# Storing the half blocks of a weight matrix one by one, in rows of 5 KB of which 1 KB is padding

**Profile.** How to read it: one execution, slowest core, us unless ns; L and a number is a source line. 1 busy time by engine, 2 the same in 40 slices (tenths; PEclk the granted TensorE clock), 3 DMA queues, 4 the chain that set the end, 5 groups by cost and what they waited for, 6 DMA issues and landing times.

```text
span 250.9 us, 4589 instructions; the slowest of 8 cores (233.4 to 250.9 us)
## 1 busy us (share of the span) xinstructions
PE 230.9 (92%) x1579; PEld 221.8 (88%) x1579; DVE 163.5 (65%) x247; ACT 114.2 (46%) x215; POOL 125.5 (50%) x111
## 2 busy tenths in 40 slices
PE   7487995399998999999999999999999999999993
PEld 7477995298988999999999999999999999999992
DVE  1356999999978844864297345873486465863572
ACT  3355481475445444643263434733453525533533
POOL 2426899999777539353615625361815443310000
PEclk9889999588888888888888888888888888999999
DMA  5999800014740683077114461068015551152113
GB/s 92 315 210 329 284 13 0 1 43 147 195 185 3 178 249 117 3 188 257 62 44 94 152 259 42 1 191 307 6 46 156 135 217 42 24 188 84 44 42 125
DMA packets 13862, 31.78 MB, mean 127 GB/s; under 512 B 2064, under 2 KB 2064, under 8 KB 13840
## 3 DMA queue, kind: packets, MB, share of 16 engines
q1 hardware_dynamic: 10368, 20.98, 24.7%
q0 software_dynamic: 3328, 10.50, 16.0%
q10 hardware_dynamic: 144, 0.02, 0.0%
HBM read 23.09 MB, written 8.39 MB: 125 GB/s over the span
## 4 chain that ended last, share of the span: by engine, by line
PE 67%; POOL 7%; issue 6%; DMA 3%; DVE 1%; ACT 1%; POOLq 0%; ACTq 0%; DVEq 0%
PE acc_a L962 23%; PE acc_c L962 15%; PE acc_b L962 15%; PE z_ps L1067 8%; POOL m_raw L420 5%; DMA b_raw<-b_rows,rows 3%; PE z_ps L1074 3%; POOL s_sum L402 2%; PE acc_b L940 1%; PE acc_a L1047 1%; PE acc_c L1047 1%; POOL g_raw L334 1%; DVE m_quad L744 1%; DVE stack L791 0%; POOL g_raw L365 0%
## 5 line engine op out<-in xcount | busy, mean ns | idle before, releaser
L962 PE MATMUL acc_a<-m_lo,left_hi 128*128 128x256 f32 x184 | 39.6, 300 | 0.0
L760 DVE SCALAR_TENSOR_TENSOR b_now<-b_raw,b_now 64x1024 fp32r<-64x1024 f32 x16 | 25.1, 1570 | 12.8 <-ACT b_now L546 12.5
L962 PE MATMUL acc_c<-m_quad,left_hi 128*128 128x288 f32 (+1 forms) x128 | 29.2, 313 | 4.7 <-DVE m_quad L744 4.0
L962 PEld LDWEIGHTS acc_a<-m_lo,left_hi 128*128 128x128 f32 x184 | 31.6, 213 | 0.0
L546 ACT ACTIVATE b_now<-b_raw 128x1024 fp32r<-128x1024 f32 x16 | 18.4, 1153 | 27.4 <-PE z_ps L1074 24.0
L962 PE MATMUL acc_b<-m_lo,left_hi 128*128 128x256 f32 x136 | 29.4, 301 | 0.0
L334 POOL DMA_INDIRECT a_raw<-a_rows,rows x16 | 20.3, 1268 | 17.7 <-DVE m_quad L744 10.9
L962 PE MATMUL acc_c<-m_quad,left_lo 128*128 128x272 f32 (+1 forms) x128 | 28.1, 304 | 0.0
L962 PEld LDWEIGHTS acc_c<-m_quad,left_hi 128*128 128x128 f32 x128 | 22.7, 215 | 6.2 <-issue 5.5
L962 PE MATMUL acc_c<-m_lo,left_hi 128*128 128x256 f32 x128 | 27.8, 302 | 0.0
L962 PE MATMUL acc_a<-m_hi,left_hi 128*128 128x256 f32 x120 | 25.9, 300 | 0.0
(11 more groups left out here) (109 smaller groups left out, 555.8 us busy)
## 6 DMA issues: line engine op xcount, KB each, us to landing
x_in<-x SPq DMA_DIRECT2D x32, 256.0 KB
out<-z_out SPq DMA_DIRECT2D x31, 256.0 KB
m_raw<-wt SPq DMA_DIRECT2D x8, 512.0 KB, 11.0
a_raw<-a_rows,rows POOLq DMA_INDIRECT x16
g_raw<-w,rows POOLq DMA_INDIRECT x16
b_raw<-b_rows,rows POOLq DMA_INDIRECT x16, 5.9
out<-chain SPq DMA_DIRECT2D x1, 256.0 KB
ids<-tokens ACTq DMA_DIRECT2D x1, 17.0 KB, 3.4
```

The lines of the kernel that those rows point to most:

```text
L760: nc.vector.scalar_tensor_tensor(low, b_raw[P // 2:P, s, 0:O], b_raw[P // 2:P, s, O:O + 1], low, ALU.mult, ALU.subtract)\
L962: done = mm(cols, part[:, n % LEFT_RING, k, :], rhs, start=starts and k == 0 and part is left_hi and side is hi, stop=k == KH - 1 and part ...
```

**Timings so far.**

| | us |
|---|---|
| median of 3 runs | 239.54 |
| lowest, highest | 238.24, 240.81 |
| span of the profiled execution, slowest core (core 2) | 250.9 |
| span of the profiled execution, fastest core (core 1) | 233.4 |
| PE busy in that span of 250.9 | 230.9 (92%) |
| DVE, ACT, POOL busy | 163.5, 114.2, 125.5 |

**Task.**

```python
def _L0_cond_ref(x, subjects, weights):          # x (128, 128, 1024), 8 subjects, weights (8, 128, 128)
    w = weights[subjects]
    return jnp.einsum('bct,bcd->bdt', x, w)

def _L1_cond_ref(x, W, A, Bm, scalings, adapter_idx):   # W (1024, 1024), rank 16, 8 adapters
    H = jnp.einsum('btd,od->bto', x, W)
    xa = jnp.einsum('btd,brd->btr', x, A[adapter_idx])
    delta = jnp.einsum('btr,bor->bto', xa, Bm[adapter_idx])
    return H + delta * scalings[adapter_idx][:, None, None]

x = x + _L0_cond_ref(x, itok_B_0_7, L0_cond_weights)
x = x + _L1_cond_ref(x, L1_cond_W, L1_cond_A, L1_cond_Bm, L1_cond_scalings, itok_B_0_6)
```

**Modification.** In DRAM the weights were an array wt of (2, 2, 128, 4, 512): for each block, a row of 8 KB for each partition, with both halves (4 KB each) in it. A load of a half read 128 pieces of 4 KB that lay 8 KB apart. Now the array is (2, 2, 2, 128, 1280): each half block has rows of its own, of 4 KB of data and 1 KB of zeros, so a load reads 128 pieces of 4 KB that lie 5 KB apart. The padding isn't read. The host array grows from 4 MB to 5 MB; all else, the order of the loads too, is as it was.

```diff
+PITCH = 256

 def cond_resid_kernel(nc, x, tokens, w0, wt, a_rows, b_rows, out):
-    HALF = wt.shape[-1]
+    HALF = BANK

             def load_m(name, h):
                 i, j = int(name[1]) - 1, int(name[2]) - 1
-                sp.dma_start(m_block(name, h), wt[i, j, :, h * HK:(h + 1) * HK, :]).then_inc(m_landed[name][h], 16)
+                sp.dma_start(m_block(name, h), wt[i, j, h, :, 0:HK * HALF].rearrange("p (k c) -> p k c", k=HK)).then_inc(m_landed[name][h], 16)

-    wt = np.ascontiguousarray(W.reshape(2, O // 2, 2, KT // 2, P).transpose(2, 0, 4, 3, 1)[:, ::-1])
+    wt = np.zeros((2, 2, 2, P, KT // 4 * (O // 2) + PITCH), W.dtype)
+    wt[..., :KT // 4 * (O // 2)] = W.reshape(2, O // 2, 2, 2, KT // 4, P).transpose(2, 0, 3, 5, 4, 1)[:, ::-1]\
+        .reshape(2, 2, 2, P, KT // 4 * (O // 2))
```

**After the run.** Run time went down by 0.66%.

| | before | after |
|---|---|---|
| median of 16 runs each, us | 239.07 | 237.49 |
| lowest, us | 238.01 | 236.41 |
| ratio of after to before, 95% interval | | 0.9934 [0.9907, 0.9960] |
| spans of the eight cores in the trace, us | 233.8 to 237.0 | 233.1 to 234.9 |
| their mean granted TensorE clock | 0.960 to 0.971 | 0.967 to 0.978 |

The change makes the kernel 0.66% faster, 1.58 us between the medians. The forecast was 239.0 us with a range of 236.6 to 241.0 us. Medians are of all runs, while the ratios leave out runs in a slower state, in which some cores fall behind, and for the same reason the trace of the kernel before that is used for comparisons is a second one, in which all eight cores had nearly the same clock.

What follows compares the result with a forecast made beforehand. The prediction took the start to be bound by DMA engines 91 to 105% busy from 4 to 28 us, and the rest by TensorE. It summed 239.5 - 0.5 = 239.0 us, with a range of 236.6 to 241.0 us.

Steps and rivals of the forecast that it cites:

- The change acts only on the start: Start of the kernel: only the first traffic's arrival shifts, passed on at most one to one; afterwards TensorE sets the pace.
- The rates speak for little of that: Loads at the start: little sign that rows 8 KB apart read slowly, with 381 GB/s from 16 to 20 us.
- The slow stretch from 4 to 8 us: Loads at 226 GB/s; at the next stretch's 346 GB/s, bytes come 1.4 us sooner; about a third counted, 0.5 us.
- Slower by 1.2 us: Weight loads at the start: pieces straddle more DRAM boundaries, 4.2 MB take about a tenth longer, giving 240.7 us.
- within 1% had 0.71: Whole kernel time: chance 0.71 of within 1%, beside 0.20 for faster and 0.09 for slower by over 1%.

**Why the prediction was right in direction and range, and what was mis-sized.**

**Where the time came from.** The main cause is that the pieces of the weights are read faster from the new layout. By the packets in the traces, one 4 KB piece of the weights took 239 ns before and 219 ns after (means of the 1,024 pieces of each of the eight cores; 366 and 261 ns for those that started in the first 8 us), while a 2 KB piece of x in the same 32 us took 102 and 101 ns. The last piece landed at 25.1 us before and 22.8 us after. The forecast expected less, 0.5 us, because a high rate on one core spoke against slow reading; that core turned out to be the faster of two that share a sum.

In the first 8 us two neighbouring cores together read 276 GB/s before (mean of four pairs) and 365 GB/s after. The first cast of weights starts at 8.5 us before and 6.9 us after (means of the eight cores), GpSimd's last difference of blocks, called T, at 50.1 and 48.8 us, and the spans are 235.7 and 234.2 us. So 1.3 of the 1.5 us in the spans is there at 50 us already, on an engine whose instructions take the same time in both traces (2,949 and 2,961 ns by the median on core 0). From the last T to the end it is 185.6 us before and 185.4 us after, so that the rise of TensorE's mean granted clock (0.960 to 0.971 before, 0.967 to 0.978 after) brings nothing of note behind the start.

The lead isn't gained in the first 8 us alone. At 12 us a core had read 2.6 MB in all with either layout. From 12 to 16 us the mean rate of a core was 199 GB/s before and 311 GB/s after, and at 20 us it had read 4.5 MB before and 5.1 MB after.

**What shows it.** Four other layouts of the same bytes, each run in the full kernel, with means over the eight cores from one trace each (12 KB on another chip, its ratio to the kernel before there):

| rows | ratio to before, 95% | one piece, ns | first cast, us | last T, us | mean span, us |
|---|---|---|---|---|---|
| both halves in 8 KB (before) | 1 | 239 | 8.5 | 50.1 | 235.7 |
| one by one, 5 KB (the change) | 0.9934 [0.9907, 0.9960] | 219 | 6.9 | 48.8 | 234.2 |
| one by one, 4 KB, no padding | 0.9945 [0.9912, 0.9978] | 215 | 6.9 | 48.7 | 233.7 |
| both halves in 9 KB | 0.9934 [0.9899, 0.9970] | 220 | 7.1 | 49.4 | 234.6 |
| one by one, 12 KB | 0.9950 [0.9904, 0.9996] | 222 | 7.1 | 49.2 | 235.0 |
| one by one, 8 KB | 1.0147 [1.0107, 1.0186] | 282 | 8.5 | 54.9 | 240.6 |

Neither half of the change, the storing one by one or the padding, is needed if the other is there. What the four layouts with ratios below 1 have in common is that a load's pieces fall in both 4 KB slots of an 8 KB stretch (slots counted from the start of the array). The 8 KB rows put all eight loads into one slot, and lose 4.8 us at the last T and 4.9 us in the span. The kernel before put every load into one slot too, but its neighbour in the queue into the other, and stands in between. That is the rule that fits all six; it is inferred from them. Other explanations fell: that any distance of a power of two is bad, and that a larger array moves the other tensors to better places, with the 4 KB rows, whose array is as large as before; that a load should touch little memory with 9 and 12 KB.

**Point by point.**

- *The change acts only on the start, and what it gives there is handed on at most one to one.* Right in the main. The shifts of the last T and of the mean span agree within 0.6 us in every layout (+4.8 and +4.9 us with 8 KB rows, -1.3 and -1.5 us with the change, -1.4 and -2.0 us with 4 KB rows). Of the 2.3 us by which the last weights came sooner, 1.3 us reached the last T.
- *"The rates speak for little of that": the 381 GB/s of core 1 between 16 and 20 us, with weights in the old layout among the loads, was taken as a sign that rows 8 KB apart cost little.* This step failed. The 381 GB/s were one core's share of an uneven pair: in the same trace and stretch its neighbour, core 0, had 243 GB/s, together 624. After the change the two had 320 and 317, together 637. And the cost showed in other stretches: for the mean core, 167 against 235 GB/s from 4 to 8 us and 199 against 311 GB/s from 12 to 16 us.
- *The slow stretch from 4 to 8 us bounds the gain near 1.4 us, of which a third, 0.5 us, was counted.* The 0.5 us are the mis-sized term. The last T came 1.3 us sooner and the kernel measured 1.58 us less, three times what was counted and a little above the bound. The bound had come from the wrong core, too: core 1, with a clock of 0.97 where six others had 0.85 to 0.86, was among the faster in loading, and from 4 to 8 us it gained nothing (226 to 211 GB/s). In that same trace four cores read only 111 to 129 GB/s in the first 8 us and had the latest last T, at 50.1 to 50.7 us; after the change no core read less than 165 GB/s and the latest last T was at 49.4 us. The metric is the slowest core. That the bound was close to the outcome was luck.
- *Slower by 1.2 us if pieces at multiples of 5 KB straddle more boundaries.* Didn't happen: such pieces took 219 ns, those at multiples of 4 KB 215 ns.
- *Chances: within 1% had 0.71.* That is where it fell, 0.66% faster, with an interval (0.40 to 0.93% faster) that lies clear of no change.

In its section Latency and other measured facts, in the row "HBM row pitch at large powers of two", the Trainium skill's page "DMA: Bandwidth & Descriptors" tells of copies that slow down with rows a large power of two apart (it lists 512 KiB and more) and advises padding a row by a few KiB or storing tiles contiguously. Both remedies worked here, at a pitch of only 8 KB: the padded rows of 5, 9 and 12 KB and the contiguous ones of 4 KB. But padding that led from 4 KB rows to 8 KB rows did harm, 1.0147 of the time before.

**What stays open.** No run shows what the two slots are in the memory. Rows of 24 KB, an even multiple of 4 KB but no power of two, were not tried; so it isn't shown whether one load is slow because its pieces share a slot, or because they lie a power of two apart with gaps between them (8 KB, and 16 KB in a run of loads alone). That the kernel before and the 8 KB rows, at one distance, differ by 1.5% speaks for slots. With only the loads running, 8 KB rows cost 1.5 us more than 5 KB rows for 4.2 MB (16.2 against 14.6 us), while in the kernel they cost 6.1 us at the last T (54.9 against 48.8 us). The very start of the program, or the gathers and x beside the weights, may make it worse; neither was tried apart. In that run of loads alone the layout before took 15.3 us and both halves in 9 KB 14.9 us, too close to tell. That 12 KB rows gain a little less than 5 KB rows may be real or noise.

**What to carry to other kernels.**

When a load takes pieces out of longer rows, look at which addresses one load touches, not at the total. Loads whose 4 KB pieces all fell in the same 4 KB of each 8 KB took longer here: 239 ns a piece, or 282 ns where neighbouring loads shared the slot, instead of 215 to 222 ns. Store what one load reads contiguously, or pad the row by 1 KB. Add up neighbouring cores, and look at the ones that load slowest, before judging whether a layout costs anything: one core's high rate may be its neighbour's loss. Compare the times of single pieces too, as the rates of a stretch also hold the other traffic.

**What the runs showed of the hardware.**

- Padding can hurt as much as help: rows of 4 KB data padded to 8 KB made this kernel 1.5% slower than unpadded pairs, and 2% slower than rows of 5 KB (1.0147 to 0.9934); a piece took 282 ns against 239 and 219.
- Two neighbouring cores split their sum unevenly, 122 and 168 GB/s, 112 and 166, 151 and 106, 164 and 116 in the first 8 us before, and which of them is ahead changes: in the other trace cores 4 and 5 had 126 and 168.
- With nothing but loads running, the same 4.2 MB took 17.1 us in the second round and 14.6 us in the eighth, in the same layout (rows of 5 KB).
